# Dividing 3125 columns as 512 x 5, 384 and 181 instead of 512 x 6 and 53 in a four-layer graph network

## The chip, the cores and the metric

The kernel is one program on one core of a Trainium2 chip. The metric is the time of one execution on the device in microseconds (us). The profiled execution has a span, from its first to its last instruction, that is a little shorter than its time. TensorE's granted clock is given as a share of 2.4 GHz; half of that is its other level.

## The reference

Four pre-norm graph layers run over 3125 nodes of 128 features and 100000 edges, sorted by target:

```
x = x + L0(relu(layernorm(x)))    # three GCN layers: segment_sum(norm * (h @ W)[src], dst) + b
x = x + L1(relu(layernorm(x)))    # one-head graph attention
x = x + L2(relu(layernorm(x)))    # eight-head attention, output projection, batch norm, FFN, batch norm
x = x + L3(relu(layernorm(x)))    # segment_sum(h[src] * w, dst), w = norm * exp(-lam * dt)
```

All arithmetic that matters here is float32.

## The kernel before

The nodes are padded to 3200, which is 25 blocks of 128. The features lie on the 128 partitions, the nodes along the columns. In L0 and L3 the sum over the edges is a product with a dense matrix of 3125 x 3125 edge weights. An earlier stage builds this matrix in DRAM (A_w for L0, A_w3 for L3).

The columns are walked in pieces. CHUNKS (line 47) lists the pieces over the padded 3200 columns, STREAM (line 49) the same pieces over the 3125 real ones: six of 512, and a last one of 128 in CHUNKS or 53 in STREAM.

A dense walk takes the pieces of STREAM in order. For each piece TensorE runs 25 matmuls, one for each block h of source nodes (line 1086 in L0, line 2333 in L3). They accumulate in one PSUM bank; the block's features are the weights, and 128 rows of the dense matrix by the piece's columns are the moving data. In L0 the blocks that lie in the piece get one more matmul each, against a unit matrix (line 1091). An fp32 matmul stands in the trace as two passes, each with a weight load (LDWEIGHTS) ahead of it. L0 walks the columns three times, once a layer (l = 0, 1, 2), and L3 once.

The dense matrix comes from DRAM in parts of five blocks by the width of the piece (HS = 5, so five parts a piece), on SyncE's queue (lines 232 and 1048 in L0, line 2293 in L3), into a ring of six buffers. SyncE issues part u when TensorE has finished part u - 6. A part is 128 x 5 packets, each as long as a row of the piece.

After a piece, VectorE reads its bank: in L0 it scales by the degree (line 1130) and applies bias and ReLU (line 1133) or, in the last layer, adds to x (line 1135). For the next layer TensorE multiplies each block by the weights (rows, line 1062), and ScalarE copies the result to the row buffer (line 1107). The rows of piece c - 1 are made after piece c. Those of the last piece are made inside the next layer, ahead of its block 20. In the first piece of a layer TensorE waits, at every fourth block, for the copies of the piece in which that block lies (lines 1081 and 1082).

In L3 the first rows are turned by TensorE (line 2312) and scaled by ScalarE (line 2350) before the walk. After each piece VectorE adds it to x (line 2362), TensorE turns x back into rows (line 2321), ScalarE copies them (line 2354), and SyncE stores them (lines 2299 and 2301), behind all loads in its queue.

The other stages that walk CHUNKS: the first rows of L0 (lines 580 to 617; ScalarE copies the pieces with an even number, VectorE the odd ones), spreads of a per-node value over all partitions (line 209, one matmul a block, read by lines 1114, 1181, 1202 and 1757), and the steps from the division to the second batch norm in L2 (lines 2109 to 2261). The layer norms walk pieces of 400, and the QKV product of L2 (line 1847) goes by blocks.

Of the kernel before, what the change touches and what calls it, by code (L numbers as in the profile page):

```python
# [14 lines left out]
P = 128  # L15
N = 3125
D = 128
E = 100000
NB = -(-N // P)
NP = NB * P  # L20
# [23 lines left out]
SRL = 800  # L44
SROWS = E // SRL
CW = 512
CHUNKS = [(c, min(CW, NP - c)) for c in range(0, NP, CW)]

STREAM = [(c, min(CW, N - c)) for c in range(0, NP, CW)]
HS = 5  # L50
NSL = NB // HS

# [16 lines left out]
def gnn(nc, x, src, dst, edge_weight, edge_weight_n2, edge_weight1, W0, b0, W1, b1, W2, b2, k1, ka,  # L69
# [38 lines left out]
    with ctx:  # L108
# [906 lines left out]
        with stage():  # L1015
# [21 lines left out]
            with nc.Block() as block:  # L1037
# [12 lines left out]
                @block.tensor  # L1050
                def _(pe):
                    def rows(l, c):

                        i = (l - 1) * NCH + c
                        c0, w = CHUNKS[c]
                        pe.wait_ge(l_h, i + 1)
                        if i >= 4:
                            pe.wait_ge(l_hc, i - 3)
                        if i == 0:
                            pe.wait_ge(sp_act, NCH)  # L1060
                        for j in range(w // P):
                            last = nc.tensor.matmul(ps[4 + i % 4][:, j * P:(j + 1) * P], HT[:, c0 + j * P:c0 + (j + 1) * P], wW[l], start=True, stop=True)
                        last.then_inc(l_hr, 1)

                    g_pe(pe)
                    u = 0
                    for l in range(3):
                        for c, (c0, w) in enumerate(STREAM):
                            i = l * NCH + c
                            if i >= 4:  # L1070
                                pe.wait_ge(l_ev, i - 3)
                            for h in range(NB):
                                if c == 0 and l and h == 20:
                                    rows(l, NCH - 1)
                                if i == 0 and h == 20:

                                    for k in range(NCH):
                                        if k >= 4:
                                            pe.wait_ge(sp_act, k - 3)
                                        spread(ps[4 + k % 4], DC, k).then_inc(sp_pe, 1)  # L1080
                                if c == 0 and l and h % 4 == 0:
                                    pe.wait_ge(l_hc, (l - 1) * NCH + h // 4 + 1)
                                if h % HS == 0:
                                    pe.wait_ge(r_ld[u % RING], 16 * (u // RING) + 16)
                                own = c0 <= h * P < c0 + w
                                last = nc.tensor.matmul(ps[i % 4][:, 0:w], HR[:, l % 2, h, :], slot(u)[:, h % HS, 0:w],  # L1086
                                                        start=(h == 0), stop=(h == NB - 1 and not own), skip_group_check=True)
                                if own:

                                    o, n = h * P - c0, min(P, c0 + w - h * P)  # L1090
                                    last = nc.tensor.matmul(ps[i % 4][:, o:o + n], HR[:, l % 2, h, :], ident[:, 0:n],
                                                            start=False, stop=(h == NB - 1), skip_group_check=True)
                                if h % HS == HS - 1:
                                    u += 1
                                    last.then_inc(r_used, 1)
                            if l < 2 and c:
                                rows(l + 1, c - 1)
# [1167 lines left out]
        with stage():  # L2265
# [14 lines left out]
            with nc.Block() as block:  # L2280
# [4 lines left out]
                @block.sync  # L2285
                def _(sp):
                    g_sp(sp)
                    u = 0
                    for c0, w in STREAM:
                        for k in range(NSL):  # L2290
                            if u >= RING:
                                sp.wait_ge(r_used, u - RING + 1)
                            sp.dma_start(RG[:, u % RING, :, 0:w], A_w3[:, HS * k:HS * k + HS, c0:c0 + w]).then_inc(r_ld[u % RING], 16)
                            u += 1
                    for c, (c0, w) in enumerate(CHUNKS):
                        sp.wait_ge(o_cp, c + 1)
                        b0_, m = c0 // P, w // P
                        if c0 + w <= N:
                            sp.dma_start(out[c0:c0 + w, :].rearrange("(b p) d -> p b d", p=P), OUT[:, b0_:b0_ + m, :]).then_inc(o_st, 16)
                        else:  # L2300
                            sp.dma_start(out[c0:N, :], OUT[0:N - c0, b0_, :]).then_inc(o_st, 16)
                    sp.wait_ge(o_st, 16 * NCH)

                @block.tensor
                def _(pe):
# [19 lines left out]
                    for c, (c0, w) in enumerate(STREAM):  # L2325
                        if c >= 4:
                            pe.wait_ge(o_add, c - 3)
                        for h in range(NB):
                            if c == 0 and h % 4 == 0:
                                pe.wait_ge(o_hc, h // 4 + 1)  # L2330
                            if h % HS == 0:
                                pe.wait_ge(r_ld[u % RING], 16 * (u // RING) + 16)
                            last = nc.tensor.matmul(ps[c % 4][:, 0:w], HR[:, h, :], RG[:, u % RING, h % HS, 0:w], start=(h == 0), stop=(h == NB - 1))  # L2333
# [54 lines left out]
```

## Time and profile before

| what | value |
|---|---|
| median of 3 runs | 2460.11 us (2458.83 to 2460.66) |
| the profiled execution: its own time | 2456.04 us |
| its span | 2454.3 us |
| mean granted clock of TensorE | 0.94 |
| TensorE busy | 2082.5 us (85%) |
| VectorE, ScalarE, GpSimd busy | 66%, 48%, 31% |
| L0's three dense layers | from about 498 to 937 us |
| L3's dense walk | from about 2312 to 2449 us |

PE is TensorE, PEld its weight loads, DVE VectorE, ACT ScalarE, SP SyncE; SPq is SyncE's queue with its DMA issues. An L and a number is a line of the kernel. A busy share is an average over stages with different limits, so a stage is read by its own stretch of the trace. Ends of matmuls are modelled, so the pace of TensorE is best read from starts and from the pieces of the chain.

### The profile page before, as it was taken

What the parts mean: (1) busy time and instruction counts of PE and PEld (TensorE: products, weight loads), DVE (VectorE), ACT (ScalarE), POOL (GpSimd) and SP (SyncE); (2) the same over time, 40 slices, a digit from 0 to 9 for tenths busy, and PEclk for the clock granted to TensorE, in tenths of its full rate; (3) what the DMA queues carried; (4) which work ended last, traced back from release to release, by engine and by line L of the source; (5) the groups of instructions that cost most, each with busy time, mean ns of one, the idle gap of its engine ahead of it and who ended that gap; (6) DMA issues with size and microseconds to landing.
All of it is one profiled execution on the core that took longest, in us unless ns stands there. A gap on an engine that the chain in (4) does not pass through costs nothing. (4 is left out here: it accounts for less than half of the span.)

```text
span 2454.3 us, 36791 instructions
## 1 busy us (share of the span) xinstructions
PE 2082.5 (85%) x12595; PEld 1666.2 (68%) x12596; DVE 1617.2 (66%) x3602; ACT 1189.6 (48%) x3128; POOL 770.2 (31%) x848
## 2 busy tenths in 40 slices
PE   5999999889999998887877777787877777777699
PEld 4999999844545446887767677676777777764444
DVE  5999999800000003999689889898989898973100
ACT  4999999800000003887345454554545454543300
POOL 3000000000000000000377777777777777750000
PEclk7999999999999998999899999989899898987799
DMA  4355445588686972753345555545454545440585
GB/s 114 98 158 168 123 139 162 170 306 282 238 307 200 353 253 45 136 121 68 118 139 148 157 154 150 165 140 166 140 166 139 166 139 166 140 129 28 195 301 185
DMA packets 450132, 409.17 MB, mean 167 GB/s; under 512 B 198650, under 2 KB 346980, under 8 KB 449930
## 3 DMA queue, kind: packets, MB, share of 16 engines
q1 hardware_dynamic: 406116, 298.75, 40.0%
q0 software_dynamic: 38656, 106.27, 14.6%
q8 instruction: 109, 1.79, 0.3%
q10 hardware_dynamic: 5158, 1.61, 0.3%
q14 instruction: 93, 0.76, 0.1%
HBM read 275.48 MB, written 110.58 MB: 157 GB/s over the span
## 5 line engine op out<-in xcount | busy, mean ns | idle before, releaser
L1636 POOL DMA_INDIRECT l_kv_rows<-rows_kv,src_i x784 | 742.5, 947 | 265.0 <-issue 219.9
L1837 PE MATMUL psum<-w_onehot,w_lo_weighted 128*128 128x225 f32 (+4 forms) x1960 | 368.4, 338 | 29.3 <-DVE w_onehot L1731 28.6
L1837 PEld LDWEIGHTS psum<-w_onehot,w_lo_weighted 128*128 128x128 f32 x1960 | 343.3, 205 | 54.4 <-DVE w_onehot L1731 46.7
L1086 PE MATMUL psum<-l_dense_in,l_h_rows 128*128 128x512 f32 (+1 forms) x870 | 349.5, 548 | 0.0
L744 PE MATMUL psum<-w_onehot,w_lo_weighted 128*128 128x225 f32 (+4 forms) x1960 | 339.8, 319 | 4.5 <-DVE w_onehot L717 4.5
L1731 DVE TENSOR_SCALAR w_onehot<-psum,blk_key 128x225 f32<-128x225 f32 (+4 forms) x980 | 336.5, 383 | 0.0
L744 PEld LDWEIGHTS psum<-w_onehot,w_lo_weighted 128*128 128x128 f32 x1960 | 319.6, 191 | 7.9 <-DVE w_onehot L717 4.6
L1672 ACT ACTIVATE w_lo_weighted<-w_lo,blk_w 128x128 f32<-128x128 bf16 x980 | 307.4, 391 | 0.0
L1821 PE MATMUL psum<-l_messages_exps,l_onehot 128*64 128x136 f32 x1568 | 209.5, 288 | 114.0 <-DVE l_messages_exps L1788 113.9
L1130 DVE TENSOR_TENSOR l_layer_out<-psum,dinv_bcast 128x512 f32<-128x512 f32 (+1 forms) x21 | 13.1, 623 | 428.4 <-PE psum L1086 413.3
L764 ACT ACTIVATE w_lo_weighted<-w_lo,blk_w 128x128 f32<-128x128 bf16 x882 | 273.7, 397 | 21.5 <-DVE w_lo L710 20.3
L1821 PEld LDWEIGHTS psum<-l_messages_exps,l_onehot 128*64 128x64 f32 x1568 | 184.6, 141 | 128.6 <-DVE l_messages_exps L1788 126.8
L1086 PEld LDWEIGHTS psum<-l_dense_in,l_h_rows 128*128 128x128 f32 x870 | 151.0, 191 | 146.4 <-issue 146.4
L717 DVE TENSOR_SCALAR w_onehot<-iota,blk_key 128x225 f32<-128x225 f32 (+4 forms) x980 | 232.0, 303 | 0.0
L1626 POOL MEMSET l_accT_z<- 128x6400 f32 x1 | 5.4, 5436 | 717.2 <-POOLq L93 717.2
L1810 PE MATMUL psum<-l_q_window,l_onehot_t 64*128 64x128 f32 x1568 | 138.5, 311 | 88.5 <-DVE l_products L1769 87.2
L1769 DVE TENSOR_TENSOR l_products<-l_kv_rows,psum 128x1024 f32<-128x1024 f32 x98 | 118.7, 1211 | 111.9 <-DMA l_kv_rows<-rows_kv,src_i 110.3
L1287 PE MATMUL psum<-l_rows,l_scores_d 128*128 128x129 f32 (+2 forms) x1300 | 158.8, 279 | 29.0 <-DVE l_scores_d L1268 28.9
L1810 PEld LDWEIGHTS psum<-l_q_window,l_onehot_t 64*128 64x128 f32 x1568 | 118.2, 213 | 92.1 <-issue 90.0
L1287 PEld LDWEIGHTS psum<-l_rows,l_scores_d 128*128 128x128 f32 x1300 | 151.5, 194 | 36.7 <-DVE l_scores_d L1268 36.7
L710 DVE TENSOR_TENSOR w_lo<-iota,blk_src_lo 128x640 bf16<-128x640 f16 x196 | 160.2, 817 | 0.5 <-issue 0.3
L1655 ACT ACTIVATE psum<-l_scores 128x64 f32<-128x64 f32 x98 | 22.3, 228 | 284.7 <-DVE l_scores L1779 270.1
(286 smaller groups left out, 2754.0 us busy)
## 6 DMA issues: line engine op xcount, KB each, us to landing
l_dense_in<-dense_w SPq DMA_DIRECT2D x105, 1280.0 KB, 6.4
dense_w<-w_columns SPq DMA_DIRECT2D x25, 1600.0 KB, 8.5
dense_w<-w_columns SPq DMA_DIRECT2D x12, 3200.0 KB, 12.8
counts<-w_count_columns SPq DMA_DIRECT2D x25, 800.0 KB, 5.2
l_dense_in_early<-dense_w SPq DMA_DIRECT2D x15, 1280.0 KB, 6.6
l_kv_rows<-rows_kv,src_i POOLq DMA_INDIRECT x784
l_q_window<-rows_q SPq DMA_DIRECT2D x196, 32.0 KB
rows_kv<-w_columns SPq DMA_DIRECT2D x5, 640.0 KB, 3.3
```

The costliest lines, as they stand in the source:

```text
L710: V.tensor_tensor(LB[:, k, :, :], iota128[:, None, :].to_broadcast(shape), LO[:, :, j:j + 1].to_broadcast(shape), ALU.is_equal).then_inc(s ...
L717: last = V.tensor_scalar(OH[:, k, o:o + n], iota400[:, a:a + n], KEY[:, t, j:j + 1], None, ALU.is_equal)
L744: last = nc.tensor.matmul(A_PS[p % 2][:, j % 2, a:a + n], LW[:, k, t, :], OH[:, k, o:o + n], start=(t == 0), stop=(t == TB - 1), skip_grou ...
L764: last = nc.scalar.activation(LW[:, j % SL, t, :], LB[:, j % SL, t, :], ACT.Copy, scale=weights[:, t, j:j + 1])
L1086: last = nc.tensor.matmul(ps[i % 4][:, 0:w], HR[:, l % 2, h, :], slot(u)[:, h % HS, 0:w], start=(h == 0), stop=(h == NB - 1 and not own), ...
L1287: last = nc.tensor.matmul(ps[bank][:, at:at + hi - lo], SM[:, q, k * P:(k + 1) * P], HR1[:, b, lo:hi], start=False, stop=False, skip_group ...
L1636: pool.indirect_dma_start(out=KV[:, k, t, :], out_offset=None, in_=t_kv, in_offset=bass.IndirectOffsetOnAxis(ap=srcI[:, g, t:t + 1], axis= ...
L1672: last = nc.scalar.activation(BLW[:, j % SL, t, :], BLB[:, j % SL, t, :], ACT.Copy, scale=W3C[:, t, j:j + 1])
L1731: last = V.tensor_scalar(BOH[:, j % SL, o:o + n], IOTA[:, a:a + n], KEY[:, t, j:j + 1], None, ALU.is_equal)
L1810: last = nc.tensor.matmul(Q_PS[:, t % 2, t // 2 * D:(t // 2 + 1) * D], OHT[a, g % 2, t // 2, :], QW[a, g % NS, :], start=True, stop=True)
L1821: last = nc.tensor.matmul(s[0:W, 0:MC], OH[:, g % 3, t, :], ME[:, g % 2, t, :], start=(t == 0), stop=(t == TILES - 1))
L1837: last = nc.tensor.matmul(B_PS[j % 2][:, a:a + n], BLW[:, j % SL, t, :], BOH[:, j % SL, o:o + n], start=(t == 0), stop=(t == TB - 1), skip ...
```

## The change

CHUNKS is written out: five pieces of 512, one of 384 and one of 256. STREAM cuts the same list at 3125, so its last two pieces are 384 and 181 wide. All stages that walk either list take the new widths. In the first piece of a layer the waits for copied rows now stand at the first block of each piece (blocks 0, 4, 8, 12, 16, 20 and 23) instead of at every fourth block. The last store of the output has two blocks, the second of 53 rows, so it becomes two stores.

```diff
 CW = 512
-CHUNKS = [(c, min(CW, NP - c)) for c in range(0, NP, CW)]
-
-STREAM = [(c, min(CW, N - c)) for c in range(0, NP, CW)]
+CHUNKS = [(0, 512), (512, 512), (1024, 512), (1536, 512), (2048, 512), (2560, 384), (2944, 256)]
+CHUNK_OF = {c0 // P: c for c, (c0, _) in enumerate(CHUNKS)}
+
+STREAM = [(c, min(w, N - c)) for c, w in CHUNKS]
...
-                                if c == 0 and l and h % 4 == 0:
-                                    pe.wait_ge(l_hc, (l - 1) * NCH + h // 4 + 1)
+                                if c == 0 and l and h in CHUNK_OF:
+                                    pe.wait_ge(l_hc, (l - 1) * NCH + CHUNK_OF[h] + 1)
...
-                            sp.dma_start(out[c0:N, :], OUT[0:N - c0, b0_, :]).then_inc(o_st, 16)
-                    sp.wait_ge(o_st, 16 * NCH)
+                            z = (NB - 1) * P
+                            sp.dma_start(out[c0:z, :].rearrange("(b p) d -> p b d", p=P), OUT[:, b0_:NB - 1, :]).then_inc(o_st, 16)
+                            sp.dma_start(out[z:N, :], OUT[0:N - z, NB - 1, :]).then_inc(o_st, 16)
+                    sp.wait_ge(o_st, 16 * (NCH + 1))
...
-                            if c == 0 and h % 4 == 0:
-                                pe.wait_ge(o_hc, h // 4 + 1)
+                            if c == 0 and h in CHUNK_OF:
+                                pe.wait_ge(o_hc, CHUNK_OF[h] + 1)
```

## Rows read from the trace of the kernel before

**Rows 1.** The page: the span, TensorE's busy time, shares of the last chain.

```profile
span 2454.3 us, 36791 instructions
...
PE 2082.5 (85%) x12595; PEld 1666.2 (68%) x12596; DVE 1617.2 (66%) x3602; ACT 1189.6 (48%) x3128; POOL 770.2 (31%) x848
...
PE 6%; issue 0%; ACT 0%; ACTq 0%
```

**Rows 2.** The chain in order of time, in L3: start, us, what, passes.

```profile
2312.24 0.33 PE psum L2312
2312.57 42.93 PE psum L2333 x100
...
2421.63 21.46 PE psum L2333 x50
2443.09 0.44 PE psum L2321 x4
2443.52 5.52 PE psum L2333 x50
2449.04 0.47 PE psum L2321 x4
```

**Rows 3.** Stretches of L0 and L3: length, busy of each engine, clock, DMA share, GB/s.

```profile
498.00:643.00 145.00, 144.51 (x429) 72.30 (x430) 5.88 (x10) 8.24 (x23) 0.00 (x0) 0.99 0.75 254
...
2355.00:2443.00 88.00, 88.00 (x219) 39.69 (x218) 2.75 (x4) 2.34 (x4) 0.00 (x0) 1.00 0.74 246
```

**Rows 4.** Waits of SyncE's queue: total us, times, longest.

```profile
SPq L232 <- PE psum L1086: 316.2, 83, 9.5
...
SPq L2293 <- PE psum L2333: 130.8, 29, 19.7
```

**Rows 5.** Timeline of TensorE, narrow piece of L0's first layer: start, us, instructions.

```profile
644.47 1.22 PE L1086 MATMUL psum<-l_dense_in_early,l_h_rows 128*128 128x53 f32 x10
...
645.52 4.63 PE L1086 MATMUL psum<-l_dense_in,l_h_rows 128*128 128x53 f32 x40
...
649.99 0.39 PE L1091 MATMUL psum<-ident,l_h_rows 128*128 128x53 f32 x2
```

**Rows 6.** Line 209 in L0: durations in ns, first and last start in us.

```profile
L209 PEld LDWEIGHTS psum<-ident,l_dinv x50: 190/190/192, 517.9 to 523.7; 128*128 128x128 f32 x50
L209 PE MATMUL psum<-ident,l_dinv x50: 272/275/276, 518.4 to 523.8; 128*128 128x128 f32 x50
```

**Rows 7.** Timeline of VectorE during QKV: first and last of five in step.

```profile
1196.27 0.48 DVE L1754 TENSOR_SCALAR w_columns<-psum,l_inv_std 128x256 f32<-128x256 f32 x1 [0.38 <-PE psum L1847]
...
1199.72 0.48 DVE L1754 TENSOR_SCALAR w_columns<-psum,l_inv_std 128x256 f32<-128x256 f32 x1 [0.38 <-PE psum L1847]
```

**Rows 8.** Stretches with loads of 2048-byte packets, and of one part of 212-byte packets.

```profile
655.00:660.00 5.00, 5.00 (x15) 2.35 (x14) 0.00 (x0) 0.00 (x0) 0.00 (x0) 1.00 1.05 393
917.50:922.00 4.50, 4.50 (x12) 1.95 (x11) 0.00 (x0) 0.00 (x0) 0.00 (x0) 1.00 0.14 30
```

**Rows 9.** VectorE: groups by shape (count, busy, mean ns); the end of L0.

```profile
L1130 DVE TENSOR_TENSOR l_layer_out<-psum,dinv_bcast 128x512 f32<-128x512 f32 x18 | 12.4, 691 | 413.3 <-PE psum L1086 413.3
...
936.94 0.21 DVE L1130 TENSOR_TENSOR l_layer_out<-psum,dinv_bcast 128x53 f32<-128x53 f32 x1 [4.26 <-PE psum L1091]
937.19 0.27 DVE L1135 SCALAR_TENSOR_TENSOR xT<-l_layer_out,vec,xT 128x53 f32<-128x53 f32 x1
```

**Rows 10.** Timeline where the first rows of L0 are made: ScalarE, SyncE's store.

```profile
480.96 3.46 ACT L595 ACTIVATE l_h_rows<-psum,l_row_scale 128x128 f32<-128x128 f32 x13 [0.82 <-DVE l_row_scale L610]
...
484.13 3.06 SPq L808 DMA_DIRECT2D counts<-w_count_columns  x1
```

**Rows 11.** Timeline of L1: the last two copies of the spread.

```profile
968.94 0.58 ACT L1181 COPY l_src_attn<-psum 128x512 f32<-128x512 f32 x1 [1.20 <-PE psum L209]
969.16 0.29 DVE L1202 COPY l_src_attn<-psum 128x128 f32<-128x128 f32 x1 [0.43 <-PE psum L209]
```

**Rows 12.** Timeline at the end: the issue of the last store.

```profile
2450.56 0.41 SPq L2301 DMA_DIRECT2D out<-l_out_rows  x1
```

## The prediction

> **What bounds the kernel now.** I read the page first, for the share of each engine and the chain that ended last. TensorE is busy for 85% of a span of 2454.3 us, and the chain consists of TensorE almost alone [rows 1]. That share is an average over stages, so I went on to the chain in order of time. In the last stage (L3) it runs through the dense product of line 2333 without a break, piece after piece [rows 2]. The reader is to see two prices there. Fifty passes (25 fp32 matmuls, each recorded as two passes) of 512 columns take 21.46 us (42.93 us for the first 100), which is 429.3 ns a pass or 0.8385 ns a column. Fifty passes of the last piece, of 53 columns, take 5.52 us, which is 110.4 ns a pass or 2.08 ns a column. A 53-wide pass at the price of the wide ones would be 44 ns. So the last piece of every walk pays 66 ns a pass for something that is not columns.
>
> Then the stretches by time: in the dense layers of L0 and in L3 TensorE is busy for the whole stretch, at a granted clock of 0.99 and 1.00, its level of 2.4 GHz [rows 3]. So the price is no matter of the clock, and nothing in these stretches makes TensorE wait. SyncE, which issues the loads of the dense matrix, waits for TensorE to give buffers free (29 and 83 times) [rows 4]: the loads run ahead, up to the six slots of the ring. Last, the timeline of L0 at the narrow piece: 10 and 40 passes of 53 columns at 644.47 and 645.52 us, then the own-block matmul at 649.99 us [rows 5]. From 644.47 to 649.99 us these are 50 passes in 5.52 us: the same 110.4 ns as in L3. There are four such walks: three layers in L0 and one in L3.
>
> **What the 110 ns is.** The spreads in L0 are 50 passes of 128 columns; they start from 518.4 to 523.8 us, 49 steps in 5.4 us, again 110 ns [rows 6]. So 53 and 128 columns cost the same: a floor, not a price per column. Each pass has a weight load of its own, of 128 columns, and the floor is the pace at which these follow one another. Above the floor, QKV gives a width between: its 256-wide matmuls feed VectorE and ScalarE in turn, and VectorE, which takes every second one, starts from 1196.27 to 1199.72 us four periods apart [rows 7]. That is 3.45/4 = 0.8625 us for two matmuls of two passes each, or 215.6 ns a pass, 0.842 ns a column. The points 256 and 512 lie on 0.835 ns a column plus 2 ns; the floor of 110 ns ends near 130 columns.
>
> **The change part by part.** *Dense product, four walks.* Removed are 50 passes of 512 and 50 of 53 columns in each walk; added are 50 of 384 and 50 of 181. The columns stay (565), and so does the count of instructions. Interpolated between the points above, 384 columns cost 0.835 x 384 + 2 = 322.6 ns and 181 cost 153 ns, above the floor. A walk takes 50 x (429.3 + 110.4 - 322.6 - 153) = 50 x 64.1 ns = 3.2 us less, all of it on the path [rows 2, 3]. Four walks: 12.8 us. Bounds: with a price strictly per column (0.8385) it is 50 x (539.7 - 322.0 - 151.8) = 3.3 us a walk, 13.2 us in all; with the price of the 256-wide passes (0.842) 3.2 us. The own-block matmul for block 23 moves from the sixth piece to the seventh; there are 25 in a layer as before, so it costs nothing more.
>
> A rule speaks against splitting here. The Trainium skill (Perfetto Trace Analysis, Matmuls) says "Larger matmuls are more efficient than smaller matmuls, when possible", and 384 replaces 512. The rows show what that is worth, 0.8385 against 0.842 ns a column at half the width; on 384 columns and 50 passes it is under 0.1 us a walk, and it is in the bounds above.
>
> *Loads.* The parts of the sixth piece shrink from 2048 to 1536 bytes in each packet, those of the seventh grow from 212 to 724. The bytes are the same. A part has 640 packets. At full load, 655 to 660 us, the DMA engines moved 393 GB/s of 2048-byte packets at a share of 1.05: 84 engine-us for 960 packets, 88 ns a packet, 3.5 us a part. Around one part of 212-byte packets (917.5 to 922 us) the share was 0.14: 10 engine-us for 640, 16 ns a packet [rows 8]. 724 bytes lies between, by length 36 ns or 1.4 us a part; TensorE eats a 181-wide part in 1.5 us. A part is asked for six parts ahead, though, so the narrow parts load during the piece of 384 columns, whose parts take 3.2 us each. I take zero. Bounds: the gap in which the big parts of the next layer must arrive grows from 5.5 to 7.7 us, which can't win anything since TensorE doesn't wait now; a loss is the second rival.
>
> *Joints.* The last piece is longer by 128 columns in everything that follows it. VectorE takes 691 ns for 512 columns and 0.21 us for 53 in line 1130, 1.05 ns a column, 0.13 us for 128. (1) At the end of L0 two such instructions stand in a row ahead of the next stage (936.94 and 937.19 us) [rows 9]: +0.27 us. Between layers they are covered: the rows of the last piece are asked for at block 20 of the next layer, 20 x 0.86 = 17 us later. The wait for their copies moves from block 24 to block 23, behind three matmuls (2.6 us) instead of four, and two copies on ScalarE take 0.5 us, by 3.46 us for 13 [rows 10]. No cost; without that cover it would be 0.3 us a layer. (2) The first rows of L0: ScalarE copies 14 blocks instead of 13, +0.27 us, done near 484.7 us, while SyncE issues the last store of that stage from 484.13 us and the stage can't end before it lands [rows 10]. Hidden: 0; at most +0.27. (3) In L1 the last two copies run side by side, ScalarE from 968.94 for 0.58 us and VectorE from 969.16 for 0.29 us [rows 11]. The first gets shorter, the second 0.13 us longer and ends at 969.58 instead of 969.52: +0.06. (4) At the head of L3 one more transpose stands ahead of the first dense matmul: 0.11 us by the four in 0.44 us, 0.33 us by the lone one at 2312.24 [rows 2]; I take 0.15, as the clock there is near its upper level. (5) At the end of L3 the transposes of the sixth piece are three instead of four (-0.11) and its copy is shorter, but SyncE issues three stores behind it instead of two, and one issue takes 0.41 us [rows 12]. The copies of both pieces end together about where they end now (1.2 us after the last dense pass); the stores start 0.3 us earlier and the third adds 0.41: +0.15, from 0 to +0.45. (6) The scaling of HT in the attention stage, out-projection, batch norm and FFN: the same seven instructions over the same columns, all at or above 128 columns, so no floor goes or comes. A longer last piece costs 0.13 us at a joint, a shorter sixth gives as much: 0, from -0.5 to +0.6.
>
> **The sum.** -12.8 + 0.27 + 0.06 + 0.15 + 0.15 = -12.2 us. The profiled execution took 2456.04 us (span 2454.3), so 2443.8 on its scale. The median of the three runs is 2460.11, 4.07 above it; on that scale the forecast is 2447.9 us.
>
> **The rivals.** *No gain.* If the 110 ns were a fixed price in each pass plus a price per column (a line through 53 and 512: 73.6 + 0.695 w), the sum over 384 + 181 would equal that over 512 + 53, and only the joints stay: 2460.11 + 0.6 = 2460.7. For it speaks that two points always make a line; against it the 128-wide passes, 110 ns where the line gives 163 [rows 6], and the 256-wide, 215.6 where it gives 251 [rows 7]. The same time comes out if the change doesn't reach the dense walks, but these take their widths from the changed list. The Trainium skill (TensorEngine Tiling (Array Packing), Instruction Overhead) has another floor: about 60 cycles for each matmul, so that a free size of 1 and one of 60 take the same. By that rule alone a 53-wide pass would have next to no excess and the change next to no gain, the same 2460.7; the trace differs, 110 ns at 53 and at 128 columns.
>
> *Loads not hidden (slower).* The place is the seventh piece. Its first part is issued when the fifth piece ends, its last must be there four parts into the seventh: 16.1 + 6.2 = 22.3 us for five parts. TensorE starts to wait when a part takes over 4.46 us, that is, when a 724-byte packet takes over 111 ns. Each further 1 us a part costs 5 us a walk. To lose the gain and 4.9 us more (17.1 us, 4.3 a walk) it needs 5.3 us a part, 133 ns a packet: 2465.0. Against it, full 2048-byte packets take 88 ns [rows 8].
>
> *Weight loads not hidden behind 153 ns.* A recorded load lasts 190 ns [rows 6]. If a 181-wide pass could not hide one, it would cost 190 instead of 153 ns, 1.85 us a walk, 7.4 in all: 2455.3. Against it, loads of the same 190 ns follow one another at 110 ns in the very same row.
>
> **How the numbers follow.** Forecast, with what its own bounds leave open: 0.85; no gain 0.06; loads not hidden 0.04; weight loads 0.05. The forecast's bounds: 13.2 + 0.5 - 0 = 13.7 us at best, 12.7 less joints of 0.27 + 0.27 + 0.06 + 0.33 + 0.45 + 0.6 = 10.7 at worst, 2446.4 to 2449.4. The runs of before differ by 1.8 us, so 0.9 to either side; above it I leave room for a wait of 0.6 us a walk that no row shows. That gives 2445.5 to 2452.0, some 8 in 10. A measurement of this kernel can tell about 0.2%, 4.9 us, from no change. Faster by more: the forecast, nearly whole, and a little of the weight loads, 0.87; within: no gain and most of the weight loads, 0.09; slower: the loads, 0.04.
>
> **What would show it.** In the chain of the kernel after, fifty passes of L3 should take 16.1 us for the sixth piece and 7.7 us for the seventh, where now stand 21.46 and 5.52. If the seventh takes 9.5 us, weight loads are not hidden; if the sixth and seventh together take 27, there is no floor. TensorE should still have no wait in these stretches; a wait for a load in the seventh piece or at the start of the next layer would be the second rival. The granted clock should stay at 1.00 there. From the last dense pass to the end there should be 5.3 to 5.7 us, as now 5.3. I would be wrong, too, if another stage moved by over 1 us: nothing in my sum lets it.

## The result, and the profile after

| | before | after |
|---|---|---|
| median of 5 runs each, same chip (us) | 2460.66 | 2449.79 |
| lowest and highest (us) | 2458.83 to 2467.24 | 2444.51 to 2450.54 |
| ratio, 95% interval | | 0.9934 [0.9922, 0.9945] |
| profiled execution (us) | 2456.04 | 2450.54 |
| its span (us) and mean granted clock | 2454.3, 0.940 | 2448.8, 0.939 |

The ratio on the 2460.11 us of the first runs is 2443.9 us: 16.2 us faster, between 13.5 and 19.2. The forecast was 2447.9 us, 12.2 us faster, with a range that began at 2445.5. The direction was right; the gain measured lies above the best that my bounds allowed, 13.7 us, which is just inside its interval. Five executions are few for a kernel whose executions spread over 8 us: the medians of the table are only 10.9 us apart. Measured again with 6 executions against 24 (second experiment below), the ratio is 0.9932 and the medians, 2459.20 and 2443.48 us, are 15.7 us apart. Three executions of 2768 to 4083 us, two of the kernel before and one of an experiment, stand far from all others and are in no ratio.

On the page, TensorE's busy time fell by 9.0 us against [rows 1], with the same 12595 matmul records:

```profile
span 2448.8 us, 36792 instructions
...
PE 2073.5 (85%) x12595; PEld 1676.3 (68%) x12596; DVE 1617.6 (66%) x3601; ACT 1193.3 (49%) x3129; POOL 774.5 (32%) x848
```

The chain of L3 in order of time (start, us, what, number of passes) answers to [rows 2]:

```profile
2308.45 45.31 PE psum L2336 x100
2353.77 0.44 PE psum L2324 x4
2354.20 21.46 PE psum L2336 x50
...
2419.46 0.44 PE psum L2324 x4
2419.89 16.13 PE psum L2336 x50
2436.02 0.44 PE psum L2324 x4
2436.46 7.68 PE psum L2336 x50
```

The sixth piece takes 16.13 us and the seventh 7.68, forecast as 16.1 and 7.7: 322.6 ns and 153.6 ns a pass. The chain still has nothing but TensorE between its pieces. One number is off at the top: the first hundred passes take 45.31 us, where [rows 2] has 42.93 for the same widths.

The stretches of the trace answer to [rows 3] and [rows 8] (length, busy us and count of each engine, granted clock, DMA share, GB/s):

```profile
645.00:790.00 145.00, 145.00 (x470) 78.59 (x470) 7.54 (x14) 7.79 (x28) 0.00 (x0) 1.00 0.83 283
2354.00:2436.00 82.00, 82.00 (x216) 39.31 (x215) 2.56 (x4) 2.35 (x4) 0.00 (x0) 1.00 0.77 251
915.00:918.00 3.00, 3.00 (x11) 1.77 (x10) 0.00 (x0) 0.00 (x0) 0.00 (x0) 1.00 0.59 154
```

TensorE is busy without a gap in the walks, at its upper level of the clock. The last row lies where a part of 724-byte packets arrives: 0.59 of 16 engines in 3.0 us is 28.3 engine-us for some 638 packets, 44 ns each. I had estimated 36; TensorE would have begun to wait at 111.

Single profiles of this kernel can't be subtracted as a whole. The next table cuts them at the start of the first matmul of each stage, on TensorE. Its second pair is the same two kernels again (the first two experiments below).

| stretch (us) | before | after | before again | after again |
|---|---|---|---|---|
| start to first dense matmul of L0 | 498.5 | 503.6 | 503.0 | 502.2 |
| the three walks of L0, to L1's centre matmul | 440.1 | 430.8 | 440.1 | 430.5 |
| head of L1, centre matmul to spread (layer norm) | 24.7 | 21.4 | 24.7 | 21.4 |
| spread to QKV | 227.8 | 227.6 | 227.5 | 228.0 |
| QKV to the sum after the gather (z) | 1024.2 | 1028.1 | 1024.5 | 1025.9 |
| z to L3's first dense matmul | 97.1 | 96.8 | 97.7 | 97.9 |
| walk of L3, first to last dense matmul | 136.4 | 135.6 | 137.1 | 133.1 |
| the rest of the time | 7.27 | 6.73 | 7.28 | 6.75 |
| profiled time | 2456.04 | 2450.54 | 2461.79 | 2445.83 |

The first pair differs by 5.5 us only because the execution shown of before reached L0's walks 5.1 us earlier (the last part of that stretch, from the first rows of L0 on, takes 22.1 and 22.0 us), because the gather took 3.9 us longer in the execution after, and because L3's walk gave 0.8 instead of 3.2. The second pair differs by 16.0. In both pairs the walks of L0 give 9.3 to 9.5 us, the end 0.5, and **the head of L1, which I had left out of the sum, gives 3.3**.

The head of L1 has the same instructions in both kernels. What differs is the granted clock (column PEclk; here before, then after, each from the first centre matmul to the spread):

```profile
938.60:942.30 3.70, 3.70 (x6) 1.95 (x7) 0.99 (x2) 1.01 (x2) 0.00 (x0) 0.54 0.01 2
942.30:949.00 6.70, 6.70 (x41) 5.16 (x40) 3.61 (x7) 3.02 (x6) 0.00 (x0) 1.00 0.00 0
949.00:959.40 10.40, 9.93 (x48) 9.88 (x48) 2.06 (x7) 1.23 (x5) 0.00 (x0) 0.51 0.00 0
959.40:963.30 3.90, 2.93 (x27) 2.74 (x26) 2.28 (x8) 2.61 (x9) 0.00 (x0) 1.00 0.02 4
```

```profile
934.40:944.40 10.00, 9.98 (x58) 7.67 (x58) 4.60 (x8) 4.04 (x8) 0.00 (x0) 1.00 0.00 1
944.40:951.00 6.60, 6.13 (x29) 6.08 (x30) 1.19 (x4) 1.17 (x4) 0.00 (x0) 0.50 0.00 0
951.00:955.80 4.80, 3.83 (x34) 3.63 (x33) 3.16 (x11) 2.67 (x9) 0.00 (x0) 0.98 0.02 3
```

Before, TensorE works at 0.50 (1.2 GHz) for 3.4 us at the start (938.9 to 942.3) and again for 10.2 us: 13.7 us in all. After, the clock holds through the start and falls once, for 6.8 us (944.4 to 951.2). Work at half speed loses half of its time, so 6.8 us less of it are worth 3.4; the head is 3.3 us shorter.

One thing more stands in these traces. From its rise in L0's first piece (at 502.0 us before, at 507.5 after) to this first fall the clock is at 1.00 for 436.9 us in both kernels, although the head begins 9.3 us sooner after L0's first dense matmul in the kernel after. The second pair has the same 436.9 us. So the first fall stayed where it was, counted from the rise: the head has 10.0 us behind it when the fall comes, where it had 0.3.

### The profile page after: what moved, and what is told of

The parts are those of the page before. It is cut to its first block and busy times, and to the rows that moved or that the text cites. A ratio compares the mean times of both kernels' runs of the same rounds, so it can differ in the third digit from the quotient of the medians.

```text
span 2448.8 us, 36792 instructions
## 1 busy us (share of the span) xinstructions
PE 2073.5 (85%) x12595; PEld 1676.3 (68%) x12596; DVE 1617.6 (66%) x3601; ACT 1193.3 (49%) x3129; POOL 774.5 (32%) x848
## 5 line engine op out<-in xcount | busy, mean ns | idle before, releaser
L1732 DVE TENSOR_SCALAR w_onehot<-psum,blk_key 128x225 f32<-128x225 f32 (+4 forms) x980 | 341.8, 394 | 0.0
L1087 PE MATMUL psum<-l_dense_in,l_h_rows 128*128 128x512 f32 (+2 forms) x870 | 340.8, 538 | 0.0
L1131 DVE TENSOR_TENSOR l_layer_out<-psum,dinv_bcast 128x512 f32<-128x512 f32 (+2 forms) x21 | 13.1, 624 | 419.3 <-PE psum L1087 396.6
L1087 PEld LDWEIGHTS psum<-l_dense_in,l_h_rows 128*128 128x128 f32 x870 | 156.0, 190 | 136.1 <-issue 121.5
L1811 PEld LDWEIGHTS psum<-l_q_window,l_onehot_t 64*128 64x128 f32 x1568 | 121.3, 218 | 97.1 <-issue 94.6
```

The source lines that it names most:

```text
L1732: last = V.tensor_scalar(BOH[:, j % SL, o:o + n], IOTA[:, a:a + n], KEY[:, t, j:j + 1], None, ALU.is_equal)
L1811: last = nc.tensor.matmul(Q_PS[:, t % 2, t // 2 * D:(t // 2 + 1) * D], OHT[a, g % 2, t // 2, :], QW[a, g % NS, :], start=True, stop=True)
```

## Experiments

Ratios are to the kernel before, measured together with it. The theory was: a pass costs its columns, or a floor of 110 ns; four walks win 3.2 us each; the clock at L1's head gives the rest.

**Both kernels again.** No edit; they give the table above its second pair.

> The kernel before, unchanged, against itself: a second profile and the spread of its times. Theory (the clock at the head of L1 follows from the piece that ends L0): 53-wide passes end L0, so the granted clock falls to 0.50 within 2 us after the layer norm of L1 starts, and the stretch from the start of the layer norm (line 176) to the start of the spread (line 209) takes 24.7 us again; each of the last pieces of the four walks takes 5.5 us. Rival (accident of one execution): that stretch takes any time from 21 to 25 us. Ratio of times 1.000 by both, within 0.002.

Measured: 1.0000 [0.9991, 1.0009], head 24.7 us.

> The changed kernel again. By the walks alone (3.2 us each) and the joints it is 12.2 us faster, ratio 0.9950. Theory: the clock stays at 1.00 over the first matmuls of L1's layer norm again, 21.4 us from line 177 to line 210 where before has 24.7, so 15.5 us faster, ratio 0.9937. Rival: that was an accident of the one profile, the stretch varies, and the ratio comes back to 0.9950. The start of the dense walk of L3 at the lower clock (45.3 us for its first two pieces instead of 42.9) is by both theories an accident that needn't come again.

Measured: 0.9932 [0.9918, 0.9945], head 21.4 us. The head repeats to 0.1 us in each kernel, so it is no accident of one execution.

**Is 110 ns a floor?** The kernel before, with a last piece of 128 columns instead of 53 in all four walks:

```
-STREAM = [(c, min(CW, N - c)) for c in range(0, NP, CW)]
+STREAM = CHUNKS
```

> The kernel before with the last dense piece of all four walks 128 columns wide instead of 53 (75 columns of padding are multiplied as well, their results are used by nothing that reaches the output). A floor of 110 ns a pass: the last piece takes 5.5 us as before and the walks cost the same. A fixed price plus 0.695 ns a column: the last piece takes 8.1 us, 10.4 us more over four walks, ratio 1.0042. Theory on the clock: these passes keep the array in use for nearly the whole 110 ns, so the clock at the head of L1 stays up without any gain in the walks, 21.4 us for that stretch and ratio 0.9987. If what matters is the time that the last piece takes, the clock falls as before, 24.7 us, ratio 1.000.

Measured: 0.9995 [0.9986, 1.0003]; the walks of L0 took 440.5 us (before 440.1), the head 24.7. The chain of this kernel in L3, last piece:

```profile
2448.97 5.58 PE psum L2333 x50
```

That is 111.6 ns a pass, against 110.4 for 53 columns. A price that adds a fixed part and a part per column would have made it 163 ns, 2.6 us more in each walk. The floor stands, and with it the reason for the gain. What I had expected of the clock here fell: the head took 24.7 us behind passes of 128 columns, too, and not 21.4.

The trace of before has passes that are narrower still, in the layer norm of L1, at a clock of 1.00:

```profile
L180 PE MATMUL psum<-mean_w,l_squares x31: 168/250/251, 945.7 to 949.0; 128*128 128x1 f32 x31
```

30 steps in 3.3 us are 110 ns for a single column. So 1, 53 and 128 columns cost the same, and what these passes have in common is a load of 128 columns of weights for each. That the loads set the floor is argued from this; no run isolates it. The Trainium skill (TensorEngine Tiling (Array Packing), Instruction Overhead) puts the free size below which nothing is saved at 60, with some 60 cycles; the runs here put it at 128 columns or more, at 110 ns for each pass with a weight load of its own. The measurement decides. The Trainium skill (TensorE: Matmul & The Clock Gate, LDWEIGHTS) has another figure: a load takes about its columns over 1.2 in ns, by which 128 columns are an estimated 107 ns. The pace of the loads here, 110 ns, agrees with it; the recorded duration of one, 190 ns [rows 6], does not.

**The other split.** The kernel after, with 256 and 309 instead of 384 and 181:

```
-CHUNKS = [..., (2560, 384), (2944, 256)]
+CHUNKS = [..., (2560, 256), (2816, 384)]
```

> The changed kernel with the last two pieces 256 and 309 columns wide instead of 384 and 181. Both are above the floor: 215.6 + 260 ns a pair of passes instead of 322.6 + 153, the same 475.6, so each walk costs the same; the last two pieces of L3 take 10.8 and 13.0 us. No pass at the floor ends L0, so the clock stays up at the head of L1 (21.4 us). Longer joints at the ends of L0 and L3: 0.5 us slower than the changed kernel, ratio 0.9936. If the gain came from the one width of 181 or from its packets, the walks differ by more than 0.3 us each.

Measured: 0.9947 [0.9934, 0.9961]. Its chain in L3:

```profile
2411.40 10.79 PE psum L2336 x50
2422.20 0.44 PE psum L2324 x4
2422.63 13.02 PE psum L2336 x50
```

Together 23.81 us, exactly the 16.13 + 7.68 of after: above the floor only the sum of the columns counts. The walks of L0 (430.7) and the head (21.3) are those of after, too. The end is not: the rest took 7.31 us as before, not 6.7. The interval overlaps that of after, so nothing is said on which split is better.

**Which part of the change?** The new widths in the dense walks alone (L0's layers, L3), and in all other stages alone. The edit of the first, cut; the second is its reverse:

```
+NEW = [(0, 512), ..., (2560, 384), (2944, 256)]
+CHUNKS = [(c, min(CW, NP - c)) for c in range(0, NP, CW)]
-STREAM = [(c, min(w, N - c)) for c, w in CHUNKS]
+STREAM = [(c, min(w, N - c)) for c, w in NEW]
+LAYER = [NEW, NEW, NEW]
...
-                        c0, w = CHUNKS[c]
+                        c0, w = LAYER[l - 1][c]
```

> The new widths in the dense walks of L0 and L3 alone; the first rows, all spreads and the L2 steps keep 512 six times and 128. If the whole change is in the dense walks and in the clock behind them, this is the changed kernel within 1 us: ratio 0.9934, 15.7 us faster. If the other stages bring some of the 3 to 4 us that the sum of the prediction lacked, it is 3 us slower than that, 0.9947.

Measured: 0.9930 [0.9917, 0.9944]; L0 430.6, head 21.4, rest 6.72 us.

> The opposite part: the new widths in the first rows, the spreads and the L2 steps, the old ones in all four dense walks. No floor goes in these stages, so no change by the first theory: ratio 1.000, within 0.0005, and the clock falls at the head of L1 as before (24.7 us). If these stages bring some of the rest, 3 us faster, 0.9988.

Measured: 0.9989 [0.9978, 1.0000]; L0 439.9, head 24.7, rest 7.34. This is the number for a gain outside the walks, 0.9988, and not the theory's 1.000 within 0.0005. The stages don't bear it out: the walks, the head and the end are those of before, and only the gather is shorter, 1021.4 us, which it also is in a kernel with the old widths everywhere (before with two pauses, below). The dense walks alone gave 0.9930, the whole of the gain with the head of L1 included, so nothing is left over for the other stages.

**Which walk moves the head?** Only L0's last layer in the old widths, and only L0's last layer in the new (L3 new in both):

```
+OLD = [(c, min(CW, NP - c)) for c in range(0, NP, CW)]
+LAYER = [CHUNKS, CHUNKS, OLD]        (the other: [OLD, OLD, CHUNKS])
...
-                        for c, (c0, w) in enumerate(STREAM):
+                        for c, (c0, w) in enumerate((c0, min(w, N - c0)) for c0, w in LAYER[l]):
```

> The changed kernel with the old widths (512 six times and 53) in the dense walk of L0's last layer alone. Three walks keep their gain: 9.6 us, less joints of 0.3. Theory: the piece of 53 columns ends L0 again, so the clock falls at the head of L1 and that stretch takes 24.7 us: 9.3 us faster than before, ratio 0.9962, some 6 us slower than the changed kernel. Rival: that stretch doesn't depend on it, and the kernel is 3.2 us slower than the changed one.

Measured: 0.9968 [0.9957, 0.9980]; L0 433.6, head 24.6.

> The opposite of e4 in L0: the new widths in the dense walk of L0's last layer, the old ones in its first two layers; L3 as in the changed kernel. L0's walk from its first to its last dense matmul gets 3.2 us shorter, not 9.6. Theory (the passes that end L0 decide on the clock behind them): the clock stays up at the head of L1, 21.4 us for that stretch. With L3's 3.2 us and a shorter end of 0.6 us: 6.4 + 3.3 + 0.6 - 0.3 = 10.0 us faster than before, ratio 0.9959. Rival (all layers count for that clock): 24.7 us for the stretch, 6.7 us faster, 0.9973.

Measured: 0.9976 [0.9963, 0.9989]; L0 437.0, head 21.4. By stages L0 and its end came as the theory had it: L0 wins 6.6 us with two walks and 3.1 with one, and the head goes with the last one. The second ratio missed: 0.9959 lies outside its interval, and the rival's 0.9973 inside. The head of 21.4 us speaks against the rival; what its profile lacks is in L3, where the walk took 135.6 us, beginning at the lower clock, instead of 133.1.

**Are the narrow passes the cause, or the place where they stand?** The kernel before, with the 53-wide piece one ahead of the end in L0's last layer, so that 512-wide passes end it:

```
+LAYER = [CHUNKS, CHUNKS, CHUNKS[:5] + [CHUNKS[6], CHUNKS[5]]]
```

> The kernel before with its old widths, but L0's last layer walks its piece of 53 columns sixth and the last 512 seventh. The walk has the same passes. If the 50 passes at the floor of 110 ns just ahead of the pause bring the clock down, it now stays at 1.00 over the layer norm of L1 and the stretch up to the spread takes 21.4 us instead of 24.7; the two VectorE steps at the end of L0 get 1.0 us longer (512 instead of 53 columns), so 2.3 us faster in all, ratio 0.9990. Rival (the gain at the head of L1 comes from the width of all pieces, or from the shift in time): the clock falls again, 24.7 us, and the kernel is 1.0 us slower, ratio 1.0004.

Measured: 1.0009 [0.9996, 1.0021]; L0 443.5, head 24.7. The stretches of this kernel: narrow piece, the start of the wide one, its rest, the start of L1:

```profile
913.80:919.00 5.20, 4.82 (x45) 4.72 (x43) 0.91 (x3) 0.00 (x0) 0.00 (x0) 1.00 0.98 336
919.00:922.40 3.40, 3.40 (x5) 1.34 (x6) 0.18 (x1) 0.00 (x0) 0.00 (x0) 0.52 1.05 397
922.40:943.00 20.60, 20.60 (x55) 9.56 (x53) 0.00 (x0) 0.00 (x0) 0.00 (x0) 1.00 0.45 169
945.90:949.90 4.00, 3.97 (x7) 2.18 (x8) 1.15 (x2) 1.13 (x3) 0.00 (x0) 0.57 0.01 2
```

The clock fell right behind the narrow piece, in the middle of a walk, after an idle time of 0.38 us, and fell again at the start of L1 behind wide passes and a pause of 2.64 us. So narrow passes at the end aren't needed for the fall at L1's head, with this longer pause at least. What remained: narrow passes and then a pause bring the clock down (theory A), or what counts is when the pause comes after the walks began (theory B).

**Pauses.** A wait for work that other engines do at the end of the piece before, ahead of the first dense matmul of a layer, behind narrow passes in the kernel before and behind 181-wide ones in the kernel after:

```
                         for c, (c0, w) in enumerate(STREAM):
...
+                            if c == 0 and l:
+                                pe.wait_ge(l_hc, l * NCH - 1)
                             for h in range(NB):
```

> The kernel before with one wait more at the start of L0's second and third layer: TensorE waits there until ScalarE has copied the rows of the sixth piece, a pause of about 1.5 us behind the piece of 53 columns and the row matmuls. Theory (a run of passes at the floor and then a pause bring the clock down): at both places the clock falls to 0.50 for some 3.4 us, 1.7 us lost each beside the pause, so the stretch from the first dense matmul of L0 to the layer norm of L1 takes 440.1 + 2 x 3.2 = 446.5 us; ratio 1.0026. Rival (something else at the head of L1, such as the barrier between stages, brings the clock down): it stays at 1.00 in L0, 443.0 us, ratio 1.0012.

Measured: 1.0032 [1.0020, 1.0044]; L0 442.9, head 24.7. The list of TensorE's waits (us in total, times, longest), and the stretches around the first pause:

```profile
PE psum L1088 <- issue: 2.6, 2, 1.3
```

```profile
648.50:655.00 6.50, 6.50 (x60) 6.50 (x60) 0.99 (x4) 1.14 (x4) 0.00 (x0) 1.00 0.94 327
655.00:663.00 8.00, 6.72 (x25) 3.68 (x24) 0.00 (x0) 1.14 (x4) 0.00 (x0) 1.00 1.04 391
```

Narrow passes, eight row matmuls of 128 columns (1.1 us), then 1.3 us of nothing, and the clock stays at 1.00. Against theory A, unless the pause is too short or the row matmuls matter. The ratio is not explained by this: L0 is 2.8 us longer, as the rival had it, which makes 1.0012, and 1.0012 lies outside the interval; the theory's 1.0026 lies inside, but its falls of the clock in L0 are missing. In the profile z to L3 took 99.9 us, 2 to 3 more than in the two profiles of before; where the rest lies stays open.

> The changed kernel with the same wait more at the same two places, a pause of about 1.2 us behind the piece of 181 columns and the row matmuls. Theory (passes of 153 ns and then a pause don't bring the clock down): 1.00 throughout, 430.8 + 2 x 1.2 = 433.2 us from the first dense matmul to the layer norm of L1, ratio 0.9943. If any pause of that length brings the clock down, 436.6 us, ratio 0.9957.

Measured: 0.9964 [0.9952, 0.9976]; L0 432.9, and the head 24.7 us. The stretches of L1's head:

```profile
932.40:936.00 3.60, 3.60 (x6) 1.96 (x7) 0.75 (x2) 1.01 (x2) 0.00 (x0) 0.53 0.01 2
936.00:942.80 6.80, 6.80 (x41) 5.20 (x41) 3.85 (x7) 3.02 (x6) 0.00 (x0) 1.00 0.00 0
942.80:953.00 10.20, 9.73 (x46) 9.68 (x46) 2.06 (x7) 1.17 (x4) 0.00 (x0) 0.50 0.00 0
```

This is the pattern of before, behind passes of 181 columns and after the same pause as in the kernel after. The timelines of TensorE have it in brackets, in the kernel after and in this one:

```profile
934.42 1.92 PE L177 MATMUL psum<-xT,centre_w 128*128 128x400 f32 x5 [1.96 <-PEq L94]
```

```profile
932.39 2.19 PE L177 MATMUL psum<-xT,centre_w 128*128 128x400 f32 x3 [1.96 <-PEq L94]
```

Theory A falls: the new widths in front of it don't keep the clock up. What differs from the kernel after are the two waits inside L0 and, by them, the moment of the head, 2.1 us later.

**Shifting the moment.** One pause alone shifts the head by 1.0 to 1.6 us: before with the wait at the second layer, after with the same, before with the wait at the third:

```
+                            if c == 0 and l == 1:        (the third kernel: l == 2)
+                                pe.wait_ge(l_hc, l * NCH - 1)
```

> The kernel before with the wait of e10 at the start of L0's second layer alone, 1.4 us; the last piece is still 53 columns wide and ends L0. Theory (the clock at the head of L1 depends on the moment of the pause, counted from the first dense matmul of L0, and not on the widths): the layer norm of L1 starts 441.5 us after it, between 440.1 and 442.9 us, where the clock fell, but off both by about as much as 437.0 and 430.8, where it stayed up, lie off 438.4 and 432.2. So the clock stays at 1.00 and the stretch to the spread takes 21.4 us: 1.4 us later and 3.3 us back, ratio 0.9992. Rival (the 110 ns passes at the end of L0 bring the clock down): 24.7 us, ratio 1.0006.

Measured: 1.0010 [0.9998, 1.0022]; L0 441.7, head 24.2:

```profile
940.00:945.50 5.50, 5.48 (x9) 2.86 (x10) 1.71 (x3) 1.51 (x3) 0.00 (x0) 0.50 0.00 1
945.50:952.50 7.00, 7.00 (x48) 5.83 (x46) 2.88 (x6) 2.52 (x5) 0.00 (x0) 0.99 0.00 0
952.50:959.40 6.90, 6.43 (x31) 6.38 (x31) 1.19 (x4) 1.10 (x4) 0.00 (x0) 0.51 0.00 0
```

> The changed kernel with the wait of e11 at the start of L0's second layer alone, 1.0 us. The layer norm of L1 starts 431.8 us after the first dense matmul, between 430.8 (clock up) and 432.9 (clock down). Theory of the moment: one of the two, 21.4 or 24.7 us for the stretch, and nothing between; ratio 0.9937 or 0.9950. Rival (the pauses inside L0, whatever their sum, bring the clock down at the head of L1): 24.7 us.

Measured: 0.9933 [0.9919, 0.9947]; L0 431.8, head 23.0:

```profile
934.60:943.00 8.40, 8.40 (x44) 6.07 (x44) 4.60 (x8) 4.02 (x8) 0.00 (x0) 1.00 0.00 1
943.00:953.30 10.30, 9.84 (x46) 9.78 (x47) 1.79 (x7) 1.17 (x4) 0.00 (x0) 0.50 0.00 0
```

> As e12, with the wait at the start of L0's third layer instead of the second. Theory of the moment: the layer norm of L1 starts at the same 441.5 us after the first dense matmul as in e12, so the clock does the same as there, 21.4 us for the stretch. If e12 and e14 differ, the moment alone doesn't decide.

Measured: 1.0003 [0.9992, 1.0014]; L0 441.6, head 24.1. Two kernels whose pauses stand in different layers, but whose heads come at the same moment, have the same head (24.2, 24.1), which is for theory B. Its numbers missed, though: before was to go to 21.4 and went to 24.2, nearer to the rival's 24.7, and after has a value between, 23.0, where I had expected none. What the kernels with different moments show together:

| kernel | walks of L0 (us) | first fall, us after the head's start (minus: ahead of it) | us at 0.50 in the head | head (us) |
|---|---|---|---|---|
| after | 430.8 | 10.0 | 6.8 | 21.4 |
| after, one pause | 431.8 | 8.5 | 10.2 | 23.0 |
| after, two pauses | 432.9 | 0.2 | 3.4 + 10.2 | 24.7 |
| only last layer new | 437.0 | 10.0 | 6.8 | 21.4 |
| before | 440.1 | 0.3 | 3.4 + 10.2 | 24.7 |
| before, one pause (l = 1) | 441.7 | -1.1 | 5.7 + 6.8 | 24.2 |
| before, one pause (l = 2) | 441.6 | -1.2 | 5.6 + 6.8 | 24.1 |
| before, two pauses | 442.9 | 0.4 | 3.4 + 10.2 | 24.7 |

In each of the eight the head is 17.9 us, to 0.1, plus half of the time at the lower clock. Its length follows from where the low stretches lie, and in the kernel after a shift of 1 to 2 us is enough to go from 21.4 to 24.7. In five of the eight (after, after with one pause, before, and before with one pause at either place) the clock is at 1.00 for the same 436.9 us, from its rise in L0's first piece to the first fall of the table: one pause moved the head and not the fall. It is no constant: with two pauses it is 430.1 us after and 440.3 before, and 443.7 where only the last layer is new. So the moment of the head against the fall has a part; that the waits have no other isn't isolated, as no kernel shifts the head without a wait or other widths. That the narrow passes have none isn't shown either: every kernel whose last layer ended in 53 or 128 columns had a fall within 1.2 us of the start of L1's head, and of those that ended in 181 or 309 only one had.

None of these kernels was faster than the changed one by more than the measurement can tell.

## Why the prediction missed, step by step

**The floor and the price per column: right.** 322.6 and 153.6 ns a pass for forecasts of 322.6 and 153. A walk was to win 3.2 us: three in L0 less 0.27 for joint (1) make 9.3, measured 9.3 to 9.5. In L3 the walk was to go from 136.4 to 133.2; where the clock is at its upper level from the first dense matmul on, it takes 133.1 (after again, and after with one pause) and 133.0 (the other split). In the execution shown of after, the clock came back only at 2313.1, 4.9 us into the walk; those are the 45.31 us for the first hundred passes, and 2.4 us of the gain are missing from that profile. It is no rare case: of the eight profiles with the new widths in L3, five begin the walk at the lower clock (134.4 to 135.6 us), and the eight take 134.4 us on average. In the other eight, with the old widths (in one of them 128 for 53), the walk takes 136.4 to 138.2 us, 137.0 on average. So the fourth walk won 2.6 us on average where 3.2 were forecast, and the forecast that the granted clock stays at 1.00 there missed at the start of L3. The profile after gives 0.840 ns a column at 384 and 0.849 at 181, against 0.8385 at 512. By that, the rule that I weighed, from the Trainium skill (Perfetto Trace Analysis, Matmuls), that larger matmuls are more efficient, holds above the floor, but is worth 1% here.

**Both rivals with a mechanism of their own, and the additive price: fallen.** The last piece of 128 columns took 5.58 us, not 8.1; the seventh piece took 7.68 us, not 9.5, so weight loads hide behind 153 ns; and TensorE has no wait inside the walks, with 44 ns a packet.

**Joints (1) to (4) and (6): no fault that the total could show.** Joint (1) is right: the pause ahead of L1's first matmul goes from 1.69 to 1.96 us, +0.27. From the first rows of L0 to the first dense matmul the kernels take 22.1 and 22.0 us, so joint (2) is hidden. The transposes of joint (4) take 0.44 us in after again, where [rows 2] has 0.33, so +0.11; in the execution shown of after they fall into the lower clock and take 0.69. z to L3's walk differs by less than it differs between two executions of one kernel. Joints of 0.06 us can't be told from a stage's own spread.

**Joint (5), the end: wrong in sign.** Forecast +0.15 us (its terms, -0.3 and +0.41, make +0.11); the rest of the time went from 7.27 to 6.73, and to between 6.72 and 6.81 in every kernel that ends L3 in 384 and 181 columns. Behind the last dense pass there are 4.7 us, where 5.3 to 5.7 were forecast. The stores are issued as forecast: the first packets move 1.75 us behind the last dense pass, 2.01 before, and the last issue ends 2.14 us behind it, 1.93 before [rows 2, 12].

```profile
2444.17 0.34 DVE L2365 TENSOR_TENSOR xT<-xT,psum 128x181 f32<-128x181 f32 x1 [7.55 <-PE psum L2336]
2444.49 0.92 ACT L2357 COPY l_out_rows<-psum 128x384 f32<-128x384 f32 x2 [7.41 <-PE psum L2324]
...
2445.44 0.46 SPq L2303 DMA_DIRECT2D out<-l_out_rows  x1
2445.94 0.34 SPq L2304 DMA_DIRECT2D out<-l_out_rows  x1
```

That is the timeline of the kernel after at its end (start, us, engine, line, what). I had priced the issues and taken the landing as unchanged, but the end doesn't wait for the last issue. The stretches behind it show that, two of before and then two of after (length, busy of each engine, clock, DMA share, GB/s):

```profile
2451.05:2452.10 1.05, 0.00 (x0) 0.00 (x0) 0.00 (x0) 0.00 (x0) 0.00 (x0) 0.50 0.88 251
2452.10:2453.60 1.50, 0.00 (x0) 0.00 (x0) 0.00 (x0) 0.00 (x0) 0.00 (x0) 0.50 0.06 17
```

```profile
2445.89:2446.92 1.03, 0.00 (x0) 0.00 (x0) 0.00 (x0) 0.00 (x0) 0.00 (x0) 1.00 0.91 257
2446.92:2448.09 1.17, 0.00 (x0) 0.00 (x0) 0.00 (x0) 0.00 (x0) 0.00 (x0) 1.00 0.07 21
```

The first of each two moves the large stores, 256 KB in both kernels (192 and 64 KB after), in the same time. In the second the 53 packets of the last store follow one another on about one of the 16 DMA engines (0.07 x 16 = 1.1). They start when the large stores are done, 1.1 us (before) and 0.6 us (after) behind the end of the last issue, so the 0.41 us of the third issue is hidden. What is left of the 0.6 us beside the 0.26 is this last stretch, 1.17 us instead of 1.50; why it is shorter stays open. With 256 and 309 columns the last copy ends 1.62 us behind the last dense pass instead of 1.27, and the second large store begins 0.45 us after the first is done; of the 0.6 us, 0.37 are lost again there, and the others in a wider last pass and outside the span.

**The failed step** is the sentence "I would be wrong, too, if another stage moved by over 1 us: nothing in my sum lets it". L1's head moved by 3.3 us. I used the granted clock only inside the walks [rows 3], where it was 0.99 and 1.00, to exclude it as the reason for the 110 ns, and put every stage outside the walks and joints at nothing. The low clock from 938.9 us on, right behind the last walk, was in the same trace, and the change moves and reshapes exactly what comes ahead of it. The bound of the missing term stood there too: 13.7 us at 0.50 in a head of 24.7 us, so up to 6.8 us to be won where the clock holds. Forecast 12.2, plus 3.3 at the head, plus 0.7 for joint (5), is 16.2 us. That this meets the measured gain to 0.1 us is partly luck: the interval goes from 13.5 to 19.2, and the 0.6 that L3's walk lacked on average is not in the sum.

**The allowance for runs was too small.** I took 0.9 us from three runs. The executions of the unchanged kernel that stood beside the experiments lie between 2450 and 2465 us, and in the profiles of all kernels L0's walks start between 498 and 504 us. At the upper end of the range 2449.4 + 0.9 and four times 0.6 us are 2452.7 and not 2452.0; the miss was at the other end.

**Open** stays what exactly the clock follows at L1's head and at the start of L3. The runs show that with one pause the fall stays where it was and the head moves against it, and exclude that narrow passes in front are needed for a fall; neither gives a rule from which the 21.4, 23.0, 24.2 and 24.7 us could have been worked out.

## What to carry to other kernels

Where a row of passes, each with its own weights, ends in a piece under the floor (here 110 ns a pass, about 130 columns), give that piece columns from its neighbour: above the floor only columns cost, and for the passes it doesn't matter how they are split there. When a change alters or shifts what stands ahead of a stretch in which the granted clock is low, put that stretch into the sum with its bounds, from nothing to half of its time at 0.50, and a stretch that now begins at the upper clock with what a late rise costs (up to 2.5 us at the start of L3). And compare such kernels stage by stage: whole profiles differed here by 5.5 and by 16.0 us for the same pair.

## What was not expected of the hardware

- The same passes with the same pause of 1.96 us ahead of them took 21.4, 23.0 and 24.7 us at moments 1.0 and 1.1 us apart, since the granted clock was at 0.50 for 6.8, 10.2 and 13.7 us of them.
- Kernels whose head of L1 begins 430.8 and 440.1 us after L0's first dense matmul both had the clock at 1.00 for 436.9 us before it fell.
- The clock fell for 3.4 us in the middle of a walk, behind fifty 53-wide passes and an idle time of only 0.38 us (0.52 from 919.0 to 922.4 us), and it did not fall behind fifty such passes, eight of 128 columns and a pause of 1.3 us.
- Three stores of 192, 64 and 26 KB at the end land 0.6 us earlier behind the last dense pass than two of 256 and 26 KB, although the last is issued 0.2 us later: its 53 packets start only when the large stores are done.
